# A four-layer graph network: four blocks joined into one program for each engine, and the first layer's residual term moved onto the diagonal of its attention matrix

**Trace summary.** The page is one execution under the profiler, slowest core; times in us unless marked ns, Lnnn a source line. Parts: engine busy times, 40 slices in busy tenths (PEclk is TensorE's granted clock), DMA queues, the critical chain, the costliest instruction groups (busy, mean ns, idle before and its releaser), DMA issues. The chain is left out here.

```text
span 1464.0 us, 27802 instructions
## 1 busy us (share of the span) xinstructions
PE 1399.1 (96%) x9561; PEld 1188.3 (81%) x9561; DVE 1074.7 (73%) x2017; ACT 978.0 (67%) x1826; POOL 467.3 (32%) x494
## 2 busy tenths in 40 slices
PE   4999969999999999999999999999997999999997
PEld 2666669888888888888888888888886888888886
DVE  3799989946665766756766667667667898898895
ACT  4888866555665656656566565656556888888885
POOL 2589978700000000100100001001005556655664
PEclk9999989999999999999999999999998999999998
DMA  9100000000000000000000000000000000000001
GB/s 311 37 0 0 0 1 1 0 1 1 1 1 0 0 0 0 0 0 0 0 0 0 0 0 0 0 0 1 1 1 8 24 21 29 21 21 29 21 25 34
DMA packets 23086, 21.63 MB, mean 15 GB/s; under 512 B 3328, under 2 KB 22144, under 8 KB 23040
## 3 DMA queue, kind: packets, MB, share of 16 engines
q1 hardware_dynamic: 23040, 21.05, 4.4%
HBM read 12.66 MB, written 8.39 MB: 14 GB/s over the span
## 5 line engine op out<-in xcount | busy, mean ns | idle before, releaser
L197 POOL TENSOR_TENSOR l_ve<-l_mv,eps 128x4 f32<-128x4 f32 x32 | 14.9, 465 | 773.2 <-DVE l_mv L189 773.0
L1178 DVE TENSOR_TENSOR l_aT_lo<-l_pT,l_aT_hi 128x512 fp32r<-128x512 f32 x94 | 63.6, 690 | 120.8 <-ACT l_aT_hi L1093 120.8
L1531 POOL TENSOR_TENSOR l_logit<-l_logit,l_top 128x512 f32<-128x512 f32 x128 | 131.8, 1040 | 61.3 <-DVE l_top L1575 56.3
L1570 DVE TENSOR_TENSOR l_logit<-l_pS,mask 128x512 f32<-128x512 f32 x128 | 84.7, 683 | 41.3 <-PE l_pS L1355 41.2
L1186 DVE TENSOR_TENSOR l_d<-l_hv,l_hT 128x1024 f32<-128x1024 f32 x48 | 58.8, 1225 | 74.6 <-ACT l_hv L1101 74.2
L1101 ACT ACTIVATE l_hv<-l_pH,bh 128x512 f32<-128x512 f32 x96 | 66.2, 689 | 68.1 <-PE l_pH L960 68.1
L1107 ACT ACTIVATE l_hT_hi<-l_hT 128x512 fp32r<-128x512 f32 x64 | 39.5, 633 | 103.4 <-DVE l_hT L1194 103.4
L1476 ACT ACTIVATE l_prob<-l_logit 128x512 f32<-128x512 f32 x128 | 80.6, 630 | 33.5 <-POOL l_logit L1531 31.1
L1000 PEld LDWEIGHTS l_pT<-adjT,l_nat 128*128 128x128 f32 x752 | 90.0, 191 | 5.4 <-issue 2.9
L1093 ACT ACTIVATE l_aT_hi<-l_pT 128x512 fp32r<-128x512 f32 x94 | 54.2, 592 | 59.5 <-PE l_pT L1000 59.5
L1000 PE MATMUL l_pT<-adjT,l_nat 128*128 128x128 f32 x752 | 92.0, 275 | 0.0
(11 more groups left out here) (259 smaller groups left out, 4553.0 us busy)
## 6 DMA issues: line engine op xcount, KB each, us to landing
x_stream<-in_x SPq DMA_DIRECT2D x16, 512.0 KB, 8.2
out<-x_stream SPq DMA_DIRECT2D x32, 256.0 KB, 2.1
l_raw_w<-in_L_gnn_w_w SPq DMA_DIRECT2D x3, 512.0 KB, 8.4
l_raw_u<-in_L_gnn_u_w SPq DMA_DIRECT2D x2, 256.0 KB, 8.5
a_bc<-in_L_gnn_a SPq DMA_DIRECT2D x1, 256.0 KB, 4.0
W<-in_L_gnn_W SPq DMA_DIRECT2D x1, 256.0 KB, 4.6
l_L_gnn_Wq<-in_L_gnn_Wq SPq DMA_DIRECT2D x1, 256.0 KB, 8.5
l_L_gnn_Wk<-in_L_gnn_Wk SPq DMA_DIRECT2D x1, 256.0 KB, 8.0
```

What stands on the lines that cost most here:

```text
L1178: dve.tensor_tensor(aT[1][:, k, :], pT[k][:], aT[0][:, k, :].bitcast(F32), ALU.subtract).then_inc(a_lo_ready, 1)
L1531: pool.tensor_tensor(logit[:, r], logit[:, r], bcast(top[:, r], N), ALU.subtract).then_inc(shifted, 1)
L1570: dve.tensor_tensor(logit[:, r], pS[r][:].rearrange("p (m n) -> p m n", n=N), bcast_mid(c.mask[:], M), ALU.add).then_inc(masked, 1)
```

**Old kernel.**

| | before |
|---|---|
| time, median of 3 runs (lowest to highest) | 1465.67 us (1465.55 to 1467.01) |
| profiled execution: its own time / span | 1465.81 us / 1464.0 us |
| PE busy | 1399.1 us, 96% of the span |
| weight loads busy | 1188.3 us, 81% |
| VectorE busy | 1074.7 us, 73% |
| ScalarE busy | 978.0 us, 67% |
| GpSimd busy | 467.3 us, 32% |
| mean granted TensorE clock | 0.984 |

**Computes.**

```python
def layer0(h, W, a, beta, adj):                        # graph attention, on h = relu(layernorm(x))
    h = einsum('bnc,cf->bnf', h, W)
    s1, s2 = h @ a[:256, 0], h @ a[256:, 0]
    e = leaky_relu(s1[:, :, None] + s2[:, None, :], 0.2) * adj
    att = softmax(e, axis=2)
    return elu(einsum('bij,bjf->bif', att, h) + beta * h)

def layer1(h, adj, weight, bias):                      # graph convolution
    return einsum('bnd,do->bno', einsum('nm,bmd->bnd', adj, h), weight) + bias

# layer2: a gated graph network, three steps of gather, sigmoid gates and tanh
# layer3: graph attention with 8 heads, masked by adj

for layer in (layer0, layer1, layer2, layer3):
    x = x + layer(maximum(layernorm(x), 0), ...)
```

**Patch.** In the first layer the probabilities are scaled by the inverse total before they are transposed, and `beta` is added on their diagonal, so that one product gives `u`. `combine` and GpSimd's `beta * hw` go; the minimum with zero is taken from PSUM by VectorE, GpSimd adds the exponential to `x`, and the residual's maximum is taken from PSUM too. So the banks `pO` are held until the residual of their group is done, and `attend` of the next group waits for that. The order inside the bodies changes on TensorE, ScalarE and VectorE. The four blocks become one, with the programs of the layers one behind the other on each engine, and with waits on single semaphores where a layer needs what the one before it made.

```diff
 # prepare: one more operation
+            dve.tensor_scalar(c.beta_ident[:], c.ident[:], c.beta[:], None, ALU.mult).then_inc(beta_ready, 1)
 # layer 0, TensorE
             def turn_probs(g):
-                pe.wait_ge(prob_ready, g * GB + GB)
+                pe.wait_ge(scaled, g * GB + GB)
...
             def attend(g, p):
                 pe.wait_ge(probT_ready, g + 1)
                 pe.wait_ge(hw_ready, g * 2 + 2)
-                need(pe, u_ready, g * GB)
+                need(pe, x_ready, g * 2)
...
             def body(g, p):
                 if exists(g + 1):
                     token_rows(g + 1, 1 - p)
                 if exists(g + 2):
                     turn_tokens(g + 2, p)
+                if exists(g + 1):
+                    scores(g + 1)
                 turn_probs(g)
                 if exists(g + 1):
-                    scores(g + 1)
                     project(g + 1, 1 - p)
...
                 attend(g, p)
 # layer 0, ScalarE
             def elu_exp(g):
-                act.wait_ge(low_ready, g + 1)
-                need(act, x_ready, g)
+                act.wait_ge(low_ready, g * 2 + 2)
+                need(act, ex_added, g)
                 act.activation(ex[:], low[:], ACT.Exp).then_inc(ex_ready, 1)
...
             def body(g, p):
                 if exists(g + 1):
                     take_rows(g + 1)
+                if not isinstance(g, int) or g > 0:
+                    elu_exp(g - 1)
                 if exists(g + 2):
                     take_hT(g + 2, p)
                 if exists(g + 1):
                     take_scores(g + 1)
-                if not isinstance(g, int) or g > 0:
-                    elu_exp(g - 1)
                 take_probT(g)
                 if exists(g + 3):
                     norm(g + 3, 1 - p)
                 if exists(g + 1):
+                    probs(g + 1)
                     take_hw(g + 1, 1 - p)
...
-                    probs(g + 1)
 # layer 0, GpSimd: scale_hw and the minimum go
+            def add_exp(g):
+
+                pool.wait_ge(ex_ready, g + 1)
+                xg = c.x[:, bass.ds(g * GB, GB), :]
+                pool.tensor_tensor(xg, xg, ex[:], ALU.add).then_inc(ex_added, 1)
...
 # layer 0, VectorE
-            def combine(g, p):
+            def scale_probs(g):
+
                 dve.wait_ge(rtotal_ready, g + 1)
...
                 for b in range(GB):
-                    dve.wait_ge(o_ready, g * 2 + b // 2 + 1)
-                    dve.scalar_tensor_tensor(u[:, b, :], pO[b // 2][:, (b % 2) * D:(b % 2) * D + D],
-                                             rtotal[:, b:b + 1], bhw[p][:, b, :], ALU.mult, ALU.add
-                                             ).then_inc(u_ready, 1)
+                    dve.scalar_tensor_tensor(prob[:, b, :], prob[:, b, :], rtotal[:, b:b + 1], c.beta_ident[:],
+                                             ALU.mult, ALU.add).then_inc(scaled, 1)
 
             def clip(g):
 
-                dve.wait_ge(u_ready, g * GB + GB)
-                dve.wait_ge(ex_ready, g)
-                dve.tensor_scalar(low[:], u[:], 0.0, None, ALU.min).then_inc(low_ready, 1)
+                need(dve, ex_ready, g)
+                for k in range(2):
+                    dve.wait_ge(o_ready, g * 2 + k + 1)
+                    dve.tensor_scalar(flat(low[:, 2 * k:2 * k + 2, :]), pO[k][:], 0.0, None, ALU.min
+                                      ).then_inc(low_ready, 1)
...
             def residual(g):
-                dve.wait_ge(elu_ready, g + 1)
-                xg = flat(c.x[:, bass.ds(g * GB, GB), :])
-                dve.scalar_tensor_tensor(xg, flat(ex[:]), -1.0, xg, ALU.add, ALU.add).then_inc(x_ready, 1)
+                dve.wait_ge(ex_added, g + 1)
+                for k in range(2):
+                    xk = flat(c.x[:, bass.ds(g * GB + 2 * k, 2), :])
+                    dve.scalar_tensor_tensor(xk, pO[k][:], 0.0, xk, ALU.max, ALU.add).then_inc(x_ready, 1)
 
             def body(g, p):
 
-                if exists(g + 1):
-                    leaky_scores(g + 1)
+                behind = not isinstance(g, int) or g > 0
                 invert_totals(g)
-                if exists(g + 1):
-                    mask_scores(g + 1)
-                if not isinstance(g, int) or g > 0:
-                    elu(g - 1)
-                if exists(g + 1):
-                    maxima(g + 1)
-                if not isinstance(g, int) or g > 0:
-                    residual(g - 1)
-                combine(g, p)
-                if isinstance(g, int) and g >= G - 2:
-                    clip(g)
+                scale_probs(g)
+                if behind:
+                    clip(g - 1)
                 if exists(g + AHEAD):
...
                     norm_statistics(dve, c, norm_in, g + AHEAD)
...
+                if exists(g + 1):
+                    leaky_scores(g + 1)
+                    mask_scores(g + 1)
+                    maxima(g + 1)
                 if exists(g + AHEAD):
                     norm_moments(dve, c, norm_in, g + AHEAD)
-                if not isinstance(g, int) or g > 0:
+                if behind:
+                    residual(g - 1)
+                    dve.wait_ge(x_ready, g * 2)
+                    norm_statistics(dve, c, norm_out, g - 1)
                     norm_moments(dve, c, norm_out, g - 1)
 # layer 1: waits in place of the end of the block (ScalarE, then TensorE)
+            act.wait_ge(behind.x_ready, G * 2)
             take_y(0, 0)
...
             def project(g, p):
+                if isinstance(g, int) and g == 0:
+                    pe.wait_ge(behind.straight_lo, 5)
+                    pe.wait_ge(behind.bias3_ready, 1)
+                    pe.wait_ge(behind.x_ready, G * 2)
 # layer 2: the values of the first group and the last residual move from its end to layer 3
-            add_final(G - 1)
-            dve.wait_ge(x_ready, G * 2)
-            norm_statistics(dve, c, norm, G - 1)
-            norm_moments(dve, c, norm, G - 1)
 # layer 3, TensorE
             scores(0, 0)
+            first_values()
             turn_tokens(1)
 # layer 3, VectorE
+            masks_and_maxima(0)
             take_tokens(1)
-            masks_and_maxima(0)
+            behind.add_final(dve, G - 1)
             totals(0, 0, range(HR))
 # build: one block
+        block = ctx.enter_context(nc.Block())
...
+        @block.tensor
+        def _(pe):
+            first.tensor(pe)
+            second.tensor(pe)
+            third.tensor(pe)
+            fourth.tensor(pe)
```

More of the change, by code:

```diff
@@ L12 @@
 from concourse import mybir
+from collections import namedtuple
 from contextlib import ExitStack
@@ L77 @@
     pass
+Programs = namedtuple('Programs', 'sync tensor scalar gpsimd vector')
+AfterLayer0 = namedtuple('AfterLayer0', 'norm x_ready gated_lo straight_lo bias3_ready')
+AfterLayer1 = namedtuple('AfterLayer1', 'norm x_ready')
+AfterLayer2 = namedtuple('AfterLayer2', 'norm x_ready hv_tanh add_final')
 def rows_of(w):
@@ L229, in layer0 @@
         hw = [sb(f"hw{p}", [128, GB, D]) for p in range(2)]
-        bhw = [sb(f"bhw{p}", [128, GB, D]) for p in range(2)]
+        sb("spare", [128, 2, GB, D])
         leak, e, prob = sb("leak", [128, GB, N]), sb("e", [128, GB, N]), sb("prob", [128, GB, N])
@@ L236, in layer0 @@
         sb("lead_rows", [128, 40])
-        u, low, ex = sb("u", [128, GB, D]), sb("low", [128, GB, D]), sb("ex", [128, GB, D])
+        sb("spare_rows", [128, GB, D])
+        low, ex = sb("low", [128, GB, D]), sb("ex", [128, GB, D])
         w_raw = {k: sb(f"raw_{k}", [128, C, 2 * D]) for k in ('w3', 'w4', 'w5')}
@@ L255, in layer0, with sync_program @@
         (straight_landed, gated_landed, biases_landed, sums_ready, turned_ready, gated_hi, gated_lo, straight_hi,
-         straight_lo, biases_ready, last_bhw_ready, bv_wide_ready, bv_out_ready, bias3_ready) = map(sem, (
+         straight_lo, biases_ready, bv_wide_ready, bv_out_ready, bias3_ready) = map(sem, (
             'straight_landed', 'gated_landed', 'biases_landed', 'sums_ready', 'turned_ready', 'gated_hi', 'gated_lo',
-            'straight_hi', 'straight_lo', 'biases_ready', 'last_bhw_ready', 'bv_wide_ready', 'bv_out_ready',
+            'straight_hi', 'straight_lo', 'biases_ready', 'bv_wide_ready', 'bv_out_ready',
             'bias3_ready'))
[L260 to L269, removed]
+        (normed, rows_ready, rows_taken, t_ready, hT_ready, s_ready, w_ready, hw_ready, leak_ready, lrelu_ready, e_ready, top_ready,
+         prob_ready, rtotal_ready, scaled, pt_ready, probT_ready, o_ready, low_ready, ex_ready, ex_added,
+         x_ready) = map(sem, (
+            'normed', 'rows_ready', 'rows_taken', 't_ready', 'hT_ready', 's_ready', 'w_ready', 'hw_ready', 'leak_ready', 'lrelu_ready', 'e_ready',
+            'top_ready', 'prob_ready', 'rtotal_ready', 'scaled', 'pt_ready', 'probT_ready', 'o_ready',
+            'low_ready', 'ex_ready', 'ex_added', 'x_ready'))
+        def sync_program(sp):
             for g in range(AHEAD, G):
@@ L500, in _ @@
```

(154 more changed lines are left out.)

88 lines of the change are left out of this document (28 added, 60 removed).

**After the run.** Run time stayed within half a per cent, up by 0.45%.

| | kernel before | changed kernel |
|---|---|---|
| time, median of 8 runs (lowest to highest) | 1466.59 us (1460.11 to 1468.65) | 1473.1 us (1467.66 to 1477.04) |
| ratio, 95% interval | | 1.0045 (1.0023 to 1.0067) |
| profiled execution: its own time / span | 1465.81 / 1464.0 us | 1467.66 / 1465.8 us |
| mean granted TensorE clock of the profiled execution | 0.984 | 0.993 |

The change makes the kernel slower by 0.45%, 6.6 us. The profiled execution of the changed kernel was its fastest of eight, 5.4 us under its median, at a higher granted clock than that of before.

What follows compares the result with a forecast made beforehand. TensorE was taken to bound the first layer, where a ring through three engines would now close. Ring +20 us, tail -2, seams -16 gave +2, with contention of GpSimd's addition and VectorE's mask a small extra: 1468 us, between 1452 and 1482.

Steps and rivals of the forecast that it cites:

- a ring of waits in the first layer: First layer: banks `pO` held until the residual close a chain through three engines, 1.4 us more per group, some 14 groups.
- the joints of the layers: Three seams between layers: TensorE's 3.6 us wait for its sequencer saved at each; with the fourth layer's 5.1 us, about 16 us.
- 20 us of loss: First layer: 1.4 us more per group in some 14 groups, +20 us.
- 18 us of gain: About 16 us at the seams and perhaps 2 us in the first layer's tail.
- the first layer's tail: End of the first layer: the shorter VectorE queue gives back perhaps 2 us.
- The ring's length: First layer, one group: 4.60 + 1.05 + 4.1 + 1.82 us, 11.6 us, taken as 11.3 after some overlap.
- The period of before: First layer, kernel before: one group takes 9.87 us, bounded by TensorE, with slack on ScalarE and VectorE.
- The fourth layer's 5.1 us of waiting for the first probabilities: Fourth layer's start: TensorE's 5.1 us wait would be filled with the values and tokens, counted as gain.
- The strongest way to the other side: First layer: residual comes early enough, ring does not close, about 4 us lost, seams bring 1454 us; no chance given.

**Why the prediction was right, and where its sum was off.**

The prediction was 1468 us between 1452 and 1482, 2 us slower by its sum; measured were 1473.1 us, 0.45% slower. Its balance of one loss, through a ring of waits in the first layer, and one gain, at the joints of the layers, is what happened. But both terms were taken too large: 20 us of loss against 13, and 18 us of gain (16 at the joints, 2 in the first layer's tail) against about 6.6. These slips of 7 and 11 us are on opposite sides and partly cancel; that the sum came within 5 us of the measured time is in part luck.

**The main cause is the ring in the first layer.** The change forms `u` by one product and takes the minimum and the residual straight from PSUM, so the product's banks are free only when the residual is done. On VectorE the residual of group g - 1 stands behind the mask and the maxima of group g + 1, these need the scores of group g + 1, and TensorE begins those scores only after the attention product of group g - 1. So attention product, score rows, exponential, scaled scores, mask, maxima, residual and the next attention product form a closed chain. TensorE waited 19.2 us in 15 places for the residual, and twelve groups took 138.8 us instead of 125.5 us. With the first layer of before in the joined program the kernel took 1459.13 us (0.9955 of before, against 1.0045 with the new layer): the new layer costs 13 us. With only the residual moved ahead of the maxima the wait ahead of the attention product fell to 0.17 us, the period to 10.67 us, and the kernel took 1464.2 us (0.9996). With TensorE's old order put back the twelve groups took 138.79 us, as long as in the changed kernel, so the rival that TensorE's new order costs the time falls.

**The ring's length was summed well, and then shaved.** The prediction added rows of before to 11.6 us, took off 0.3 us for overlap, and used 11.3 us. The trace shows 11.74 us in one group and 138.78 / 12 = 11.57 us on average. Two slips inside the sum nearly cancel. From the score rows to the scaled scores it is 104.04 - 98.81 = 5.23 us and not 4.60 + 1.05 = 5.65, since the exponential fills a wait of 0.29 us that ScalarE had there, and overlaps its neighbours. From there to the end of the residual it is 4.47 us and not 4.1: the sum left out the moments (0.37 us), which also stand ahead of the residual, and priced the mask at 0.68 us where it took 0.85 beside GpSimd's addition.

**The period of before was taken from one group, and that was the term that was mis-sized.** The prediction took 9.87 us, which is TensorE's own work without a wait, and said that ScalarE and VectorE had slack. The mean of twelve groups was 125.47 / 12 = 10.46 us, because about every second group was some 1.1 us longer (one was 2.7 us longer). These rows of the kernel before show a long group, and ScalarE's waits for the normalization factors from GpSimd between 40 and 190 us:

```profile
99.62 0.66 PE L325 MATMUL y<-ident,l_prob 128*128 128x128 f32 x4 [0.39 <-ACT l_prob L440]
...
100.93 1.15 PE L309 MATMUL y<-l_rows_b,l_rows_a 2*128 2x128 f32 x8 [0.66 <-ACT l_rows_b L414]
```

```profile
L401 ACT ACTIVATE h<-x_stream,nmr,rstd 128x256 f32 (+1 forms) x52 | 27.0, 591 | 7.7 <-POOL nmr L202 7.5
```

TensorE waited 0.39 and 0.66 us for ScalarE, and ScalarE itself for GpSimd; VectorE was busy 77.67 of the 80 us from 80 to 160 us, and GpSimd 73.51. So there was less slack than was said, and taking work off these two could have been worth up to 0.6 us a group; no run shows how much of it. Against the mean of before the ring cost 11.57 - 10.46 = 1.1 us a group, 13 us in twelve groups, and not 1.4 us in 14 groups, 20 us.

**The first layer's tail got longer, not shorter.** The prediction gave 2 us back there, to a shorter VectorE queue. From the end of the 13th attention product to the second layer's first product with its weights it is 44.79 us before and 45.70 us in the changed kernel, although joining by itself shortens this stretch by 1.8 us. With the programs joined in both, it is 43.32 us with the old first layer and 45.70 us with the new one: the new first layer costs 2.4 us here too, and its last three attention products each wait for a residual, 4.6 us at the longest. The joint itself looks much shorter (16.64 to 8.97 us behind the last attention product), but that product came as much later. What the change did give back lies at the start: the first attention product ended 3.1 us sooner (41.19 against 44.27 us; in single traces of the other kernels 42.4 to 43.3 us with the new first layer and 44.4 and 45.0 us with the old one). The prediction had no term for it.

**The joints were over-sized: about 6.6 us instead of 16.** All of the change but the new first layer made the kernel 0.45% faster (1459.13 us), which is 6.6 us. A wait of TensorE for its own sequencer at a joint, 3.6 us, was read as the price of each of the three joints. In the joined program the 3.6 us ahead of the third layer became 3.1 us of waiting for VectorE's low part of the gathered features, which had to come anyway; the stretch shrank from 6.23 to 5.81 us. By comparing the one-program kernel with the same kernel in four blocks, joining is worth 6 us with the new first layer (1.0086 against 1.0045; 1 to 11 us) and 5 us with the old one (0.9991 against 0.9955; 3 to 8 us). Only some 3 us of that are seen as shorter joints (1.8, 0.4 and 0.5 us with the new first layer); where the rest lies is open, and what the granted clock does, which differs from execution to execution, is as large. The fourth layer's 5.1 us of waiting for the first probabilities were to be filled with the values and tokens. The values do stand there now, but ScalarE's copies of them come ahead of its normalization and copies of the next tokens, and all of these ahead of the first exponentials. Before, the exponentials waited for GpSimd (L1531); now GpSimd has the first logits at 1108.33 us and ScalarE begins at 1114.15 us. TensorE still waits 2.7 us for the normalized tokens and 2.8 us for the probabilities. These rows of TensorE and ScalarE at the fourth layer's start show it, first before, then in the changed kernel:

```profile
1102.26 1.17 PE L1355 MATMUL l_pS<-l_kT,l_qT 32*128 32x128 f32 x32 [2.64 <-PEq L901]
...
1110.49 0.63 ACT L1476 ACTIVATE l_prob<-l_logit 128x512 f32<-128x512 f32 x1 [2.36 <-POOL l_logit L1531]
```

```profile
1104.17 1.17 PE L1349 MATMUL l_pS<-l_kT,l_qT 32*128 32x128 f32 x32
...
1114.15 2.19 ACT L1473 ACTIVATE l_prob<-l_logit 128x512 f32<-128x512 f32 x4
```

From the first scores to the first exponential it was 8.23 us before and is 9.98 us now. From the end of the third layer's last product with the reset state to the fourth layer's first product with the values it was 27.74 us, is 23.54 us now, and was 24.86 us with the moved work alone, in four blocks and with the old first layer. That kernel took 0.9991 of before (0.9979 to 1.0002): a gain of about 1 us that is not clear of nothing.

**The balance.** New first layer +13 us, joining -5 us, moved work -1 us: +7 us, and 6.6 us were measured. The strongest way to the other side that the prediction named was a ring that does not close, at 1454 us. The kernel with the residual ahead of the maxima comes nearest to it and took 1464.2 us: in the middle groups its ring hardly holds TensorE up, but the joints bring less than the 16 us that this rival counted on too.

**What to carry to other kernels.**

When a change lets a later step read a PSUM bank directly, look for the next writer of that bank: if the last reader stands in an engine's program behind work that needs the writer's engine again, a ring closes, and its length is the sum of the durations along it, whatever the busy shares say. Take the period of before as a mean over many groups, for a single group can be the good one of two. A wait at the joint of two programs is worth only what remains when the data that stands behind it has come; look at what ended last on the other engines before it is booked as a gain.

**What the runs showed of the hardware.**

An addition on VectorE that reads two SBUF tensors took about twice as long beside a product on GpSimd that reads SBUF too. In the kernel before the residual of a middle group overlaps GpSimd's product with `beta`, and GpSimd's next small operation takes 1.18 us, where it took 0.20 us at 204.26 us; the last residual of the layer runs without such a product:

```profile
115.52 1.89 POOL L520 TENSOR_TENSOR l_bhw<-l_hw,beta 128x1024 f32<-128x1024 f32 x1
...
116.02 2.47 DVE L620 SCALAR_TENSOR_TENSOR x_stream<-l_ex,x_stream 128x1024 f32 x1
...
117.37 1.18 POOL L197 TENSOR_TENSOR l_out_ve<-l_out_mv,eps 128x4 f32<-128x4 f32 x1
```

```profile
206.52 1.25 DVE L620 SCALAR_TENSOR_TENSOR x_stream<-l_ex,x_stream 128x1024 f32<-128x1024 f32 x1
```

The same instruction took 2.47 us and 1.25 us. The longer one went on for 118.49 - 117.41 = 1.08 us after GpSimd's product had ended, and GpSimd's small operation ended with it, at 118.55 us. The Trainium skill, "SBUF — State Buffer", section "SBUF: two separate sides", says that VectorE and GpSimd share one pair of ports, which one of them holds for a whole instruction while the other waits, and that a VectorE instruction with two SBUF inputs needs it against a GpSimd instruction that reads SBUF; these times agree with that. In the changed kernel the residual reads PSUM and one SBUF tensor, two halves of 0.68 us.

The granted clock fell at some joints, where TensorE had stood idle, and not at others, and how long it stayed low differed between kernels with the same instructions there. Busy times and granted clock around the joint of the second and third layer, before and in the changed kernel:

```profile
280.00:320.00 40.00, 36.43 (x200) 31.66 (x200) 24.10 (x54) 22.64 (x41) 8.88 (x14) 0.91 0.00 1
```

```profile
280.00:320.00 40.00, 36.85 (x257) 33.95 (x256) 27.26 (x70) 22.82 (x41) 17.60 (x26) 1.00 0.00 1
```

TensorE was idle for 3.6 and 3.1 us there; the first then shows a mean clock of 0.91, so 1.2 GHz for a part of it, and the second stays at 2.4 GHz (1.00). The stretch from the third layer's first product to its first gate product took 16.22 us and 13.63 us, and 15.2 to 16.3 us in the five other kernels. The Trainium skill, "TensorE: Matmul & The Clock Gate", section "What's actually happening", says that the low level is the default, that activity releases it, and that the number of slow products differs from run to run of one kernel. Each kernel has one trace here, so the last of these is not shown directly; the mean clock of single executions of the kernel before, 0.982 to 0.987, agrees with it. So a difference of 2 or 3 us between two single traces is not read as an effect of the change where the granted clock differs too.
